# Row statistics of a norm spread over eight places of a slot, its small steps four places later

## The edit

Statistics run at places 2 to 9 instead of 2 to 5, so that the share of a place is one tile instead of two. The six combining steps start at place 10 instead of 6, the reciprocal at 17 instead of 13, with the shift and (phase 1) the token copy behind it. Order and amount of work are otherwise as before.

```diff
-    RESIDUAL_AT, STATS_AT, NORM_AT, SPREAD_AT = 1, 2, 6, 13
+    RESIDUAL_AT, STATS_AT, NORM_AT, SPREAD_AT = 1, 2, 10, 17
```

## The program it belongs to

```python
x = x + conv_ref(_ln_c(x), Wq, Wk, Wv, Wp, bp, wq, wk, wv, wa, wp)   # x: (4, 32, 49, 128)
t = _to_tokens(x)
t = t + ffn_ref(_ln_t(t), Wg, W1, b1, W2, b2)

def _ln_c(v, eps=1e-06):                    # _ln_t: the same with eps=1e-05
    m = jnp.mean(v, axis=-1, keepdims=True)
    s = jnp.var(v, axis=-1, keepdims=True)
    return (v - m) / jnp.sqrt(s + eps)

def step(v, x):                             # the neuron, one time step
    h = v + (x - v) * sg
    s = atan_spike(h - V_TH)
    v_new = h * (1.0 - jax.lax.stop_gradient(s))
    return (v_new, s)
```

## Baseline

| | |
|---|---|
| median of 3 runs | 480.38 us (480.36 to 481.53) |
| span of the profiled execution | 478.7 us |
| VectorE (DVE) busy | 366.6 us, 77% |
| TensorE (PE) busy | 341.7 us, 71% |
| ScalarE (ACT) busy | 289.7 us, 61% |
| GpSimd (POOL) busy | 220.9 us, 46% |
| chain that ended last | DVE 41%, PE 36%, DMA 6%, issue 6%, ACT 5% |

### Profiler output for the unedited kernel

One profiled execution on the slowest core, in us unless ns is written; L12 is line 12 of the kernel. 1 busy time (PEld: TensorE's weight loads), 2 busy tenths in 40 slices (PEclk: granted clock), 3 DMA queues, 4 the chain that ended last, 5 costly groups with the idle time before them and its releaser, 6 DMA issues.

```text
span 478.7 us, 9842 instructions
## 1 busy us (share of the span) xinstructions
PE 341.7 (71%) x2628; PEld 285.6 (60%) x2628; DVE 366.6 (77%) x1299; ACT 289.7 (61%) x685; POOL 220.9 (46%) x239
## 2 busy tenths in 40 slices
PE   2665956557459537753258988979999999999860
PEld 2342624324246324422147877878999899999860
DVE  5688799999978988999978787765555655699652
ACT  3476567476655464653649568645666566797641
POOL 5000000027276006647174677777777556566460
PEclk9966577775765855675569999999999999999995
DMA  5921011012121111423242224423333225655815
GB/s 158 292 66 26 9 25 18 14 25 68 36 54 53 19 18 47 113 83 111 75 116 68 73 75 126 134 77 86 100 86 94 74 76 166 214 143 155 252 44 154
DMA packets 62229, 43.38 MB, mean 91 GB/s; under 512 B 29137, under 2 KB 56825, under 8 KB 62176
## 3 DMA queue, kind: packets, MB, share of 16 engines
q1 hardware_dynamic: 53728, 28.85, 23.4%
q0 software_dynamic: 6720, 12.97, 8.7%
q10 hardware_dynamic: 1728, 0.94, 0.7%
HBM read 22.09 MB, written 19.91 MB: 88 GB/s over the span
## 4 chain that ended last, share of the span: by engine, by line
DVE 41%; PE 36%; DMA 6%; issue 6%; ACT 5%; DVEq 2%; SPq 1%; ACTq 1%; POOL 0%; POOLq 0%
PE PS L1529 13%; DVE U L1285 6%; DVE VV L1277 6%; DVE H_all L1267 6%; PE PS L1513 4%; PE PS L1514 4%; PE PS L1515 4%; PE PS L1383 3%; DVE stats L831 3%; PE PS L1459 3%; DMA H_all<-by_token 2%; DMA rows_in<-by_expert 2%; DVE spikes L1295 2%; ACT XN L637 2%; PE PS L1498 2%
## 5 line engine op out<-in xcount | busy, mean ns | idle before, releaser
L593 POOL DMA_INDIRECT by_expert<-XG,place x98 | 99.6, 1017 | 184.5 <-DVE place L992 156.4
L578 POOL DMA_INDIRECT by_token<-osp,target x112 | 115.0, 1027 | 60.9 <-issue 60.3
L715 ACT ACTIVATE hid<-PS,b1c 128x256 f32<-128x256 f32 x224 | 87.9, 475 | 54.7 <-PE PS L1515 53.7
L1529 PE MATMUL PS<-W_s,hid 128*128 x896 | 108.8, 275 | 0.0
L1529 PEld LDWEIGHTS PS<-W_s,hid 128*128 128x128 f32 x896 | 104.6, 192 | 0.0
L1513 PE MATMUL PS<-rows_high,w_high 128*128 128x256 f32 x224 | 68.6, 306 | 9.5 <-DVE rows_low L1099 6.9
L1514 PE MATMUL PS<-rows_low,w_high 128*128 128x256 f32 x224 | 63.6, 284 | 0.0
L1515 PE MATMUL PS<-rows_high,w_low 128*128 128x256 f32 x224 | 63.3, 283 | 0.0
L1383 PE MATMUL PS<-xT,wT 128*128 128x392 f32 x96 | 60.4, 760 | 0.7 <-ACT xT L648 0.7
L1115 DVE TENSOR_TENSOR osp<-PS,b2b 128x256 f32<-128x256 f32 x56 | 23.7, 423 | 38.6 <-PE PS L1529 38.1
L1277 DVE SCALAR_TENSOR_TENSOR VV<-H_all 128x196 f32<-128x196 f32 (+2 forms) x152 | 50.0, 329 | 2.9
(11 more groups left out here) (193 smaller groups left out, 537.8 us busy)
## 6 DMA issues: line engine op xcount, KB each, us to landing
rows_in<-by_expert SPq DMA_DIRECT2D x56, 130.0 KB
H_all<-by_token SPq DMA_DIRECT2D x4, 896.0 KB, 7.3
X<-in_x SPq DMA_DIRECT2D x7, 448.0 KB, 6.3
out<-X SPq DMA_DIRECT2D x6, 448.0 KB, 4.1
xT<-in_L_ffn_W SPq DMA_DIRECT2D x4, 512.0 KB
by_token<-osp,target POOLq DMA_INDIRECT x112
xT<-by_token SPq DMA_DIRECT2D x2, 896.0 KB, 10.4
y_rows<-y_cols SPq DMA_DIRECT2D x16, 98.0 KB, 4.3
```

The costliest lines, as they stand in the source:

```text
L578: pool.indirect_dma_start(by_token, bass.IndirectOffsetOnAxis(ap=target[b][:, a:a + 1], axis=0), rows_out[b][:, a, :], None, bounds_check= ...
L593: pool.indirect_dma_start(by_expert, bass.IndirectOffsetOnAxis(ap=place[g % SENDING][:, k, r:r + 1], axis=0), XG[g % SENDING][:, r, :], No ...
L715: nc.scalar.activation(hid[b][:, hb, :], PS[:, UP_BANK + hb, 0:ROWS], ACT.Gelu, bias=b1c[:, bass.ds(e * HB + hb, 1)]).then_inc(gelu_done, 1)
L1529: m = pe.matmul(PS[:, down_bank(j), a * 128:a * 128 + 128], hid[b % 2][:, hb, a * 128:a * 128 + 128], w2_rows[:, bass.ds(first * HB * C + ...
```

## Expected

It took the gaps in VectorE's dependent steps to set the gain, against a later shift delaying ScalarE: 5.6 us lost, 0.8 given back, last norms 0 to 1, +4.2 taken of about +5; 484.6 us, range 480.9 to 488.5.

## On the chip

The edit cost 1.8% of the run time.

| | before | after |
|---|---|---|
| median of 4 runs | 480.95 us (480.36 to 481.58) | 490.56 us (489.05 to 492.13) |
| ratio to before, 95% interval | | 1.0177 (1.0145 to 1.0208) |
| span of the profiled execution | 478.7 us | 488.4 us |
| DVE / PE / ACT busy | 366.6 / 341.7 / 289.7 us | 365.2 / 343.5 / 290.0 us |
| chain that ended last | DVE 41%, PE 36%, ACT 5% | DVE 39%, PE 38%, ACT 8% |

The account below looks back on a forecast made before the run.

Parts of the forecast that it names:

- Filled gaps save little: about 0.14 us each, 0.4 for seven rows.: VectorE's gaps between dependent steps: one statistic to a gap costs about 0.47 us, each newly filled gap saves roughly 0.14.
- The late shift holds up ScalarE, and VectorE waits behind it.: After a norm: ScalarE normalises only after the shift, four places later; VectorE waits for H_all's copy, slot 12 about 2 us later.
- the forecast's main rival: Gate-product and copy waits follow TensorE's other work; only filled gaps count, about 477.5 us; faster by over 0.3% given 0.10.
- Each delay is worth about 1 us.: Slots after a first norm: four places are 1.4 to 1.6 us, less 0.4 gain, so about 1 us more wait.
- The single slots: Slots 1, 3, 5 and 10 lose 0.6, 1.0, 0.8 and 1.2 us, slot 12 loses 2.0, together 5.6.
- The last norms cost 0 to 1 us.: Last norms, between pieces whose GELU shares ScalarE, cost 0 to 1 us.
- Slots 6 to 8, 13 and 15 give back 0.8.: In these slots the change was to return 0.8 us in all against the losses.
- Some of it vanishes in slack.: Whole kernel: some of the about +5 us vanishes in slack elsewhere, so +4.2 is taken.

## Review

### Why the prediction held in its direction and fell short in its size

The main cause is the four places by which the norm's way out comes later. (A place is a gap between two of VectorE's dependent neuron instructions; a slot has 24. The shift is the last small step of a norm that ScalarE needs before it can normalise rows.) With the delay alone, and statistics two to a gap as before, the kernel is 2.7% slower (ratio 1.0269); with the spreading alone, and the shift at its old place, it is 0.75% faster (ratio 0.9925). The change has both: 1.0177, or +9.6 us.

- *Filled gaps save little: about 0.14 us each, 0.4 for seven rows.* Held. With one statistic a gap takes 0.47 us, as forecast, and in slot 4 the way from the first statistic to the shift took 7.62 us in the change against 8.00 with the delay alone, 0.38 less. The spreading alone gave 3.6 us by its ratio (0.75% of 483), but its trace stood 0.22 us behind the kernel before at the end of slot 11 and then won 1.63 us in a slot where TensorE's clock was higher, so the timed gain isn't traced to the gaps.
- *The late shift holds up ScalarE, and VectorE waits behind it.* Held, and with it fell the forecast's main rival, that those waits follow other work of TensorE. ScalarE's wait for the variance went from 7.1 to 27.5 us in all, TensorE's for the normalised rows from 17.7 to 26.8, VectorE's for the copy of H_all after slot 11 from 1.09 to 3.24 us, 2.15 more where 2.0 was forecast. The Trainium skill, "Perfetto Trace Analysis", section "Tensor Engine Instruction (MATMUL, LD_WEIGHTS)", says that ScalarE and VectorE work strictly first in, first out; the trace agrees, with nothing of ScalarE's later work done in the 5.13 us that it waits in slot 11.
- *Each delay is worth about 1 us.* This is the step that failed. The prediction counted four gaps of about 0.4 us, less 0.4 us of gain. But at place 14 VectorE also updates the state of the attention's neuron (line 870, about 0.53 us); the old shift came ahead of that, the new one behind it. Four gaps at 0.395, plus 0.53, less 0.4 make 1.7 us. The timelines of VectorE show it for slot 4, before and after: the first statistic, the shift (line 885) and the update (line 870).

```profile
64.25 0.48 DVE L831 BATCH_NORM_STATS2 stats<-X 128x6 f32<-128x128 f32 x2
...
70.16 0.16 DVE L885 SCALAR_TENSOR_TENSOR ln<-ln 128x7 f32<-128x7 f32 x1
70.24 0.62 DVE L870 SCALAR_TENSOR_TENSOR VY<-y_turned,y_fires 128x392 f32<-128x392 f16 x1
```

```profile
66.66 0.29 DVE L831 BATCH_NORM_STATS2 stats<-X 128x6 f32<-128x128 f32 x1
...
72.28 0.62 DVE L870 SCALAR_TENSOR_TENSOR VY<-y_turned,y_fires 128x392 f32<-128x392 f16 x1
...
74.28 0.16 DVE L885 SCALAR_TENSOR_TENSOR ln<-ln 128x7 f32<-128x7 f32 x1
```

The way grew from 5.91 to 7.62 us: 1.71. Slots 1, 3, 5, 10 and 12, which follow a first norm and were forecast at 5.6 us in all, lost 8.25.
- *The single slots* were forecast at 0.6, 1.0, 0.8, 1.2 and 2.0; measured were 1.68, 1.90, 3.85, 0.01 and 0.81. TensorE's clock explains the spread of the last three: the gate products took 1.73 us before and 3.15 after in slot 5, and the other way round in slots 10 and 12. So it cost in one and gave back in two, and isn't what the forecast lacked. It hid part of that: in the trace of the change with slot 17 alone as before, the gate products of slots 5, 10 and 12 took what they took before the change, and these slots lost 1.97, 2.13 and 2.16 us. With the 1.68 and 1.90 of slots 1 and 3, whose gate products took as long in the change as before, that is 9.8 us at like clock, about 2 us a slot, against the 5.6 forecast. Of these 2 us the later shift explains 1.7; the rest isn't traced. A kernel with extra transposes in slot 4 had slot 5 at 2.4 GHz in its trace and yet a ratio of 1.0178.
- *The last norms cost 0 to 1 us.* Slot 17 alone cost 3.03. There ScalarE's order has the norm's root ahead of the GELU of a piece (a batch of tokens for one expert). The variance came 2.6 us later against the slot (263.79 instead of 254.39 us, with 6.76 us of delay up to there), ScalarE idled 2.57 us instead of 0.48, and VectorE then waited 2.57 us for the products behind that GELU. But in a kernel with the same instructions there (slot 4 alone as before) ScalarE idled 2.62 us and slot 17 cost only 0.98: TensorE's granted clock behind the GELU was 1.00 there, and 0.61 in the change. So about 1 us is the root that waits at the head, at the upper end of the forecast, and 2 us went with the clock. With the root moved behind the GELU and nothing else changed, slot 17 cost 0.40 us (though the next one then 1.5), and the ratio was 1.0127; with slot 17's places put back it cost 0.41 and the ratio was 1.0120; the clock stayed at 1.00 in both traces. The prediction saw that GELU and root share an engine, and named neither the waiting root nor the clock behind it.
- *Slots 6 to 8, 13 and 15 give back 0.8.* They didn't; slot 8 lost 1.71, since TensorE turned slot 7's rows late and with them the residual of slot 8 (a wait of 1.79 us, 0.47 before). A credit that the prediction didn't see came elsewhere: slots 2 and 9 won 1.27 and 1.78 us, for a later reciprocal no longer waits for the root (0.81 and 1.93 us before).
- *Some of it vanishes in slack.* It didn't: the 9.79 us of difference at the end of slot 17 stands in the end of the span (9.7 us).

What stays open is the timed worth of the clock in slots 5 and 17: single traces show 1.6 to 1.9 and about 2 us, and for slot 5 the timed runs can't tell it from nothing. That the total of one trace, +9.7 us, comes so near to the timed +9.6 is in part luck, for its slots 5 and 17 lost to the clock about what slots 10 and 12 won. Nor did a run move the small steps without the shift; in the trace it is the shift that the rows wait for last, 0.64 us in slot 11.

### What to carry to other kernels

Filling empty gaps of a dependent chain one piece at a time cost nothing by itself here, but count it from the step that another engine waits for: 0.4 us saved per norm were paid with 2.1 us of delay, 1.7 net. Spread the filler and pack the small steps ahead of the hand-over: three of them in one gap cost 0.14 us more than one, and that kernel was 0.75% faster than the one before. Count what else sits in the places that a hand-over crosses: here one update of 0.53 us made most of the difference between the delay that was forecast, about 1 us, and the 1.71 us measured in slot 4. When a hand-over moves, follow the receiving engine's own order past it: whatever stands behind the wait moves too, even if it has nothing to do with it.

### What the runs showed of the hardware

TensorE's granted clock in a short stretch isn't a property of the program alone. With the same instructions in slots 4 and 5, and an idle stretch of over 4 us ahead of the rows' turning, one trace had 1.2 GHz for the gate products (3.15 us) and another 2.4 GHz (1.73 us). They differed ahead of that stretch already: the granted clock from 71.5 to 73.5 us was 0.50 in the first and 1.00 in the second. Fourteen transposes in the idle stretch went with a granted clock of 0.57 over the stretch and 1.00 behind it, in the one trace taken of them. The Trainium skill, "Advanced Engine Details and Errata", section "Clock Domains", says that TensorE's array is gated to 1.2 GHz when idle; the second trace agrees, for its granted clock went from 1.00 to 0.50 within the idle stretch, and the pair shows that such a stretch can be followed by either level. Slot 17 shows the same: the products behind one GELU, with the same instructions ahead of them, had a granted clock of 0.61 in one trace and 1.00 in another, and the slot cost 3.03 and 0.98 us. A difference of 1.4 to 2 us in one stage between two single traces may be just that.
